# Holding back a clearing, shortening a software pipeline, and loading expert rows ahead of expert weights in a one-core adaLN block

## The edit

Three places are touched. The clearing writes wait for the last parts of x and xT. In attention, `turn` and `measure` of a block run one turn sooner (n-4), `turn_back` too (n-5), `logits` two turns sooner (n-5) and at the end of a turn, the choice, the count and the scatter two turns sooner; the loop is two turns shorter. The addition of the projection to bufA moves ahead of the scores' transpose on VectorE, and the keeping of logits to the end of its turn. In the experts, rows are issued four seats ahead of weights, and the weights and the scaled outputs have four buffers instead of three.

```diff
             blank = t["con"][...]
+            sp.wait_ge(x_late, 16)
+            sp.wait_ge(xT_late, 16)
             for k in range(SLOTS // BLANK):
                 sp.dma_start(rows[k], blank[:, k % NBLANK, :]).then_inc(cleared, 16)
...
 (score)
-                wait(pe, raw_kept, c - 5)
-                wait(pe, back_kept, c - 6)
-                wait(pe, logit_ready, c - 7)
-                wait(pe, ranked, (c - 8) // 2)
+                wait(pe, raw_kept, c - 4)
+                wait(pe, back_kept, c - 5)
+                wait(pe, logit_ready, c - 5)
+                wait(pe, ranked, (c - 6) // 2)
...
 (TensorE's loop)
-            for n in range(NBLK + 8):
+            for n in range(NBLK + 6):
                 if n < NBLK:
                     score(n)
                 if n + 1 < NBLK:
                     project_in(n + 1)
-                if 0 <= (c := n - 7) < NBLK:
-                    logits(c)
                 if 0 <= (c := n - 5) < NBLK:
+                    turn_back(c)
+                if 0 <= (c := n - 4) < NBLK:
                     turn(c)
-                if 0 <= (c := n - 6) < NBLK:
-                    turn_back(c)
-                if n >= 9 and n % 2 == 1:
-                    count((n - 9) // 2)
+                if n >= 7 and n % 2 == 1:
+                    count((n - 7) // 2)
                 if 0 <= (c := n - 2) < NBLK:
                     average(c)
+                if 0 <= (c := n - 5) < NBLK:
+                    logits(c)
                 if 0 <= (c := n - 3) < NBLK:
                     project_out(c)
...
 (GpSimd)
-                if not 0 <= n - 9 < 2 * NBATCH:
+                if not 0 <= n - 7 < 2 * NBATCH:
...
 (ScalarE)
                 if 0 <= (c := n - 5) < NBLK:
+                    keep_back(c)
+                if 0 <= (c := n - 4) < NBLK:
                     keep_raw(c)
-                if 0 <= (c := n - 6) < NBLK:
-                    keep_back(c)
-                if 0 <= (c := n - 5) < NBLK:
                     root(c)
...
 (VectorE: ot, then)
+                if 0 <= (c := n - 4) < NBLK:
+                    dve.wait_ge(projected, c + 1)
+                    nc.vector.tensor_tensor(ha, psP[:], ha, ALU.add).then_inc(added, 1)
 (the transpose and the maxima of the scores, then)
-                if 0 <= (c := n - 5) < NBLK:
+                if 0 <= (c := n - 4) < NBLK:
                     measure(c)
-                if 0 <= (c := n - 7) < NBLK:
-                    keep_logits(c)
-                if n >= 9 and n % 2 == 1:
-                    place((n - 9) // 2)
-                (the addition to bufA of block n - 4)
+                if n >= 7 and n % 2 == 1:
+                    place((n - 7) // 2)
                 (the transpose pT of block n - 1)
+                if 0 <= (c := n - 4) < NBLK:
+                    normalise(c)
                 if 0 <= (c := n - 5) < NBLK:
-                    normalise(c)
-                if n >= 8 and n % 2 == 0:
-                    choose((n - 8) // 2)
+                    keep_logits(c)
+                if n >= 6 and n % 2 == 0:
+                    choose((n - 6) // 2)
...
 (experts)
-    NX, NW, NY = 6, 3, 3
+    NX, NW, NY, LEAD = 6, 4, 4, 4
...
-            for c in range(N):
-                (expert, seat)
-                wait(sp, turned, c - NX + 1)
-                wait(sp, weight_ready, c - NX + 1)
-                (rows of c)
-                wait(sp, made, c - NW + 1)
-                (weights of c)
+            for n in range(N + LEAD):
+                if (c := n) < N:
+                    wait(sp, turned, c - NX + 1)
+                    wait(sp, weight_ready, c - NX + 1)
+                    (rows of c)
+                if (c := n - LEAD) >= 0:
+                    wait(sp, made, c - NW + 1)
+                    (weights of c)
```

More of the change, by code:

```diff
@@ L1024, in turn @@
                 pe.wait_ge(added, c + 1)
-                wait(pe, turned, min(c + 6, NBLK))
+                wait(pe, turned, min(c + 5, NBLK))
                 wait(pe, raw_kept, c)
@@ L1033, in turn_back @@
                 pe.wait_ge(normed, c + 1)
-                wait(pe, turned, min(c + 7, NBLK))
+                wait(pe, turned, min(c + 6, NBLK))
                 wait(pe, back_kept, c)
@@ L1042, in logits @@
                 pe.wait_ge(back_kept, c + 1)
-                wait(pe, turned, min(c + 8, NBLK))
+                wait(pe, turned, min(c + 6, NBLK))
                 wait(pe, logit_ready, c)
@@ L1050, in count @@
                 pe.wait_ge(picked, q + 1)
-                wait(pe, turned, min(2 * q + 10, NBLK))
+                wait(pe, turned, min(2 * q + 8, NBLK))
                 wait(pe, ranked, q)
@@ L1093, in scatter @@
             def scatter(n):
-                if not 0 <= n - 9 < 2 * NBATCH:
+                if not 0 <= n - 7 < 2 * NBATCH:
                     return
-                q, k = divmod(n - 9, 2)
+                q, k = divmod(n - 7, 2)
                 pool.wait_ge(routed, 2 * q + k + 1)
@@ L1111, in _ @@
                 scatter(c)
-            for n in range(NBLK, NBLK + 9):
+            for n in range(NBLK, NBLK + 7):
                 scatter(n)
@@ L1180, in _ @@
                 if 0 <= (c := n - 5) < NBLK:
+                    keep_back(c)
+                if 0 <= (c := n - 4) < NBLK:
                     keep_raw(c)
-                if 0 <= (c := n - 6) < NBLK:
-                    keep_back(c)
-                if 0 <= (c := n - 5) < NBLK:
                     root(c)
-                if n >= 8 and n % 2 == 0:
-                    act.wait_ge(delta_made, (n - 8) // 2 + 1)
+                if n >= 7 and n % 2 == 1:
+                    act.wait_ge(delta_made, (n - 7) // 2 + 1)
                     nc.scalar.activation(ew[:], ew[:], ACT.Exp).then_inc(ew_ready, 1)
@@ L1330, in _ @@
                                             ALU.mult).then_inc(ot_ready, 1)
+                if 0 <= (c := n - 4) < NBLK:
+                    dve.wait_ge(projected, c + 1)
+                    ha = E.bufA[:, c * BT:(c + 1) * BT]
+                    nc.vector.tensor_tensor(ha, psP[:], ha, ALU.add).then_inc(added, 1)
                 if n < NBLK:
@@ L1393, in _ @@
         def _(sp):
-            for c in range(N):
-                expert = sp.value_load(E.expert_no[0:1, c:c + 1], min_val=0, max_val=NE - 1)
-                seat = sp.value_load(E.first_seat[0:1, c:c + 1], min_val=0, max_val=SLOTS // SEAT - 1)
-                wait(sp, turned, c - NX + 1)
-                wait(sp, weight_ready, c - NX + 1)
-                sp.dma_start(xr[c % NX][:], src[:, bass.ds(seat, 1), :, :]).then_inc(x_in[c % NX], 16)
-                wait(sp, made, c - NW + 1)
-                sp.dma_start(w1[c % NW][:], t["w1"][:, bass.ds(expert, 1), :]).then_inc(w_in[c % NW], 16)
-                sp.dma_start(w2[c % NW][:], t["w2"][:, bass.ds(expert, 1), :, :]).then_inc(w_in[c % NW], 16)
+            for n in range(N + LEAD):
+                if (c := n) < N:
+                    seat = sp.value_load(E.first_seat[0:1, c:c + 1], min_val=0, max_val=SLOTS // SEAT - 1)
+                    wait(sp, turned, c - NX + 1)
+                    wait(sp, weight_ready, c - NX + 1)
+                    sp.dma_start(xr[c % NX][:], src[:, bass.ds(seat, 1), :, :]).then_inc(x_in[c % NX], 16)
+                if (c := n - LEAD) >= 0:
+                    expert = sp.value_load(E.expert_no[0:1, c:c + 1], min_val=0, max_val=NE - 1)
+                    wait(sp, made, c - NW + 1)
+                    sp.dma_start(w1[c % NW][:], t["w1"][:, bass.ds(expert, 1), :]).then_inc(w_in[c % NW], 16)
+                    sp.dma_start(w2[c % NW][:], t["w2"][:, bass.ds(expert, 1), :, :]).then_inc(w_in[c % NW], 16)
         @block.tensor
```

## The program it belongs to

```python
mod = (silu(c) @ wmod).reshape(32, 6, 1, 128)        # sa, ca, ga, sb, cb, gb
h = layernorm(x) * (1 + ca) + sa                     # x: 32 x 256 x 128
x = x + ga * ssm(h)                                  # selective scan over 256 steps, 256 channels x 16 states
h = layernorm(x) * (1 + cb) + sb
# the second half: attention over the axis of 32 (256 batches), 16 heads of 8, 8 KV heads, causal
hidden_after_attn = h + softmax(mask(q @ k / sqrt(8))) @ v @ proj.T
xn = layernorm(hidden_after_attn)                    # ln2
probs = softmax(xn @ router)                         # 8 experts, top 2, capacity 1.25
moe[token] += prob * (gelu(xn_e @ w1[e]) @ w2[e])    # ffn 512, 8192 tokens x 2
x = x + gb * (hidden_after_attn + moe)
```

## Where the time went without the edit

| what | value |
|---|---|
| median of 3 runs | 1506.69 us (1502.92 to 1507.92) |
| profiled execution | 1509.07 us, span 1507.3 us |
| TensorE matmul | 1210.2 us busy, 80% |
| VectorE | 1093.8 us, 73% |
| ScalarE | 810.7 us, 54% |
| GpSimd | 649.6 us, 43% |
| clearing writes | 74 of 528 KB |
| expert rows to landing | 2.6 us (71 loads) |
| expert weights to landing | 3.0 us (142 loads) |

### One profiled run, no edit

How to read it: one execution, slowest core, us unless ns; L and a number is a source line. 1 busy time by engine, 2 the same in 40 slices (tenths; PEclk the granted TensorE clock), 3 DMA queues, 4 the chain that set the end, 5 groups by cost and what they waited for, 6 DMA issues and landing times. The chain is left out here.

```text
span 1507.3 us, 23771 instructions
## 1 busy us (share of the span) xinstructions
PE 1210.2 (80%) x8626; PEld 743.3 (49%) x8626; DVE 1093.8 (73%) x1997; ACT 810.7 (54%) x1126; POOL 649.6 (43%) x610
## 2 busy tenths in 40 slices
PE   5599999999999998885568887875308888888868
PEld 2243434343434343324445565654207777777758
DVE  5499999999999999996926788784614444444423
ACT  3788888888888887535965555431002222222210
POOL 6454555555546151202223337765743444444430
PEclk9699999999999999997868999985559999999988
DMA  9999000000000000000000001111124555555538
GB/s 352 303 325 320 23 0 0 0 1 0 0 0 1 0 1 0 0 0 0 1 2 3 3 3 37 39 49 40 52 86 133 173 178 174 171 169 176 174 111 325
DMA packets 68757, 129.24 MB, mean 86 GB/s; under 512 B 10784, under 2 KB 29376, under 8 KB 68256
## 3 DMA queue, kind: packets, MB, share of 16 engines
q1 hardware_dynamic: 57696, 105.54, 22.0%
q0 software_dynamic: 8640, 17.97, 3.4%
q10 hardware_dynamic: 2304, 4.20, 0.7%
HBM read 105.52 MB, written 62.16 MB: 111 GB/s over the span
## 5 line engine op out<-in xcount | busy, mean ns | idle before, releaser
L722 DVE TENSOR_TENSOR_SCAN g<-a,w 128x1024 f32<-128x1024 f32 x256 | 561.0, 2262 | 17.2 <-ACT a L455 12.9
L326 PE MATMUL yp<-g,diag_cb 128*128 128x512 f32 x1024 | 481.6, 609 | 40.5 <-DVE g L722 39.2
L326 PEld LDWEIGHTS yp<-g,diag_cb 128*128 128x128 f32 x1024 | 185.2, 191 | 326.1 <-issue 225.6
L455 ACT ACTIVATE a<-dt,A 128x1024 f32<-128x1024 f32 x256 | 287.8, 1147 | 107.3 <-DVE g L722 106.8
L1500 POOL DMA_INDIRECT sums<-eyo,etoken x142 | 136.3, 960 | 211.2 <-DVE eyo L1481 189.0
L1445 ACT ACTIVATE ehid<-e_pH 128x512 f32<-128x512 f32 x142 | 84.8, 597 | 250.0 <-PE e_pH L1418 250.0
L1481 DVE TENSOR_SCALAR eyo<-e_pY,eweight 128x128 f32<-128x128 f32 x142 | 43.3, 346 | 165.4 <-PE e_pY L1427 165.4
L556 POOL TENSOR_TENSOR u<-u,tap 128x1024 f32<-128x1024 f32 x42 | 99.2, 2361 | 129.8 <-ACT tap L406 125.9
L1099 POOL DMA_INDIRECT slots<-rows,idx x128 | 124.6, 973 | 52.7 <-issue 36.4
L1427 PEld LDWEIGHTS e_pY<-w,ehid 128*128 128x128 f32 x1136 | 140.0, 194 | 3.9
L1427 PE MATMUL e_pY<-w,ehid 128*128 128x128 f32 x1136 | 140.0, 277 | 0.0
(11 more groups left out here) (222 smaller groups left out, 1847.2 us busy)
## 6 DMA issues: line engine op xcount, KB each, us to landing
slots<-in_con SPq DMA_DIRECT2D x74, 528.0 KB, 18.7
w<-in_w SPq DMA_DIRECT2D x142, 256.0 KB, 3.0
exr<-slots SPq DMA_DIRECT2D x71, 132.0 KB, 2.6
bufH<-sums SPq DMA_DIRECT2D x8, 512.0 KB, 10.8
bufA<-sums SPq DMA_DIRECT2D x8, 512.0 KB, 12.0
out<-cfo ACTq DMA_DIRECT2D x16, 256.0 KB, 5.6
bufH<-in_x SPq DMA_DIRECT2D x1, 3072.0 KB, 13.5
bufX<-in_xT SPq DMA_DIRECT2D x1, 3072.0 KB, 20.6
```

Of the source, the lines that this page charges most:

```text
L326: i = nc.tensor.matmul(yp[h][:, q * CH:(q + 1) * CH], E.diag_cb[:, h, n, :], g_[j % G_RING][:, q * CH:(q + 1) * CH], start=(n == 0), stop= ...
L455: nc.scalar.activation(a[j_ring(g, j)][:], dt[g % 2][:, h, :], ACT.Exp, scale=E.A[:, h, n:n + 1]).then_inc(decay_ready, 1)
L722: nc.vector.tensor_tensor_scan(g_[j % G_RING][:], a[j_ring(g, j)][:], w[:], 0.0, ALU.mult, ALU.add).then_inc(scanned, 1)
```

## Measured

Run time went down by 3.8%.

The changed kernel takes 1447.99 us (median of 4 runs, 1445.43 to 1449.25) against 1505.26 us for the kernel before in the same comparison: a ratio of 0.9617, 95% interval 0.9594 to 0.964, or 57.3 us less. The profiled execution took 1447.07 us, with a span of 1445.3 us.

What follows compares the result with a forecast made beforehand. The prediction took TensorE, waiting for rows, to set the experts' pace and GpSimd's scatters to set attention's end. It summed 1506.7 - 48 (experts) - 13 (attention) - 0 (clearing) = 1445.7 us, predicting 1446 us, range 1424 to 1470.

Steps and rivals of the forecast that it cites:

- experts' term: Expert stage: TensorE's waits for rows while it runs, 51.2 us, mostly go; gain 48 us.
- attention's: Attention: two scatter turns fewer at the end, 20 us, less 7 us for norm and routing; gain 13 us.
- no new limit: Expert stage: DMA engines go from 0.56 to 0.65 busy with the same bytes, so nothing new limits it.
- the half of the change that the prediction named first: Expert stage: rows go four seats ahead instead of behind the previous seat's weights; part of the 48 us gain.
- The first weights behind five loads of rows: Start of the expert stage: the first weights stand behind five loads of rows, about 3 us.
- the shorter tail: Attention's end, set by GpSimd: two scatter turns of about 10.2 us fall away, 20 us.
- even: Attention's blocks: scores waiting for late logits balance the addition to bufA no longer holding the projection; 0 us net.
- The strongest rival of the prediction: Seats stay load-bound; about 3 us of scores bare behind logits in 11 turns; 1520 us; slower given 0.03.
- the 7 us for routing work in more turns: Attention: second norm and routing enter two block turns that did without them, costing an estimated 7 us.
- The clearing: no gain: Clearing, 30 to 60 us: DMA engines are full, but the waits read there are on engines, not x; gain 0.

## Review

### Why the time was predicted right, and which of its reasons were not

**The sum: 1446 us predicted, 1448 us measured.** The prediction took 48 us off for the experts, 13 us for attention and nothing for the clearing. The new expert stage put into the kernel before by itself gave 47.2 us, the new attention by itself 4.5 us (0.5 to 7.8). So the experts' term was met, attention's was three times too large, and 5.6 us of the whole gain of 57.3 us belong to neither part by itself.

**The main cause is that in the expert stage the loads of rows are no longer held behind the loads of weights.** A seat is 256 rows of one expert; TensorE does three steps for it, `turn` on the rows, then `widen` and `narrow` with the two weights, and the SyncE queue loads rows and weights. TensorE's waits for rows fell from 87.1 us to 26.9 us, and what is left lies at the start of the stage. The change does two things there, and either one does most of it alone: with nothing but a fourth weight buffer the kernel before takes 1443.9 us against 1504.92 us, 61.0 us less; with nothing but the rows issued four seats ahead it takes 1462.61 us against 1503.89 us, 41.3 us less.

**The size of the experts' term was in part luck.** The prediction counted the idle time: 87.1 us of waits for rows, 35.9 of it before the first seat, so 51.2 us to be had, of which it took 48; it saw "no new limit". Two errors stand against each other there. The wait was worth more than its idle time: four weight and output buffers with the old order of the loads gave 61.8 us. And there is a new limit: with the rows four seats ahead added to those buffers the gain is only 47.2 us, and TensorE now waits for weights, 9.4 us in the changed kernel. So the half of the change that the prediction named first is the weaker one, and beside four buffers it costs 14.6 us (1442.12 us without it, 1456.72 us with it).

The queue's own waits show how it works. SyncE's waits from 1130 to 1400 us, first of the kernel before (times, longest us):

```profile
SPq L1401 <- PE e_pY L1427: 113.5, 57, 6.3
```

SyncE stands at the weights of a seat until the `narrow` of an older seat, which frees their buffer, has ended, and the rows of the next seat are issued only behind it. The issues of the kernel before, in order of time:

```profile
1253.70 0.33 SPq L1401 DMA_DIRECT2D w<-in_w  x1
1254.13 0.38 SPq L1402 DMA_DIRECT2D w<-in_w  x1
1255.86 0.38 SPq L1399 DMA_DIRECT2D exr<-slots  x1
```

and the matmuls that needed those rows, with TensorE's idle time ahead of them in brackets:

```profile
1253.90 0.44 PE L1410 MATMUL e_pX<-con,exr 128*128 128x128 f32 x2 [0.37 <-DMA exr<-slots]
...
1255.91 1.95 PE L1427 MATMUL e_pY<-w,ehid 128*128 128x128 f32 x16
1260.16 0.44 PE L1410 MATMUL e_pX<-con,exr 128*128 128x128 f32 x2 [2.31 <-DMA exr<-slots]
```

The rows go out 2.16 us after the first of the weights. TensorE is ready for them 1.99 us later (it starts at 1260.16 us after 2.31 us of idle time), sooner than the 2.6 us that such a load takes to land in the median. The seat that began at 1253.90 us takes 6.26 us in this way, while a seat without a wait lasts 3.73 us: 2.53 us more, for 2.31 us of idle time. The Trainium skill says in "DMA: Bandwidth & Descriptors", section "Anatomy of one DMA — SWDGE (gpsimd) path", that DMA engines do not wait on semaphores and that any such wait happens on the issuing sequencer before dispatch. The trace agrees for these loads of SyncE: the wait of 113.5 us is on the queue's own list. A fourth buffer lets the weights wait for a `narrow` one seat older, so weights and the rows behind them both go out a seat sooner. The queue still stands at that line, 60.1 us in 61 waits with four weight buffers and nothing else changed, but behind the first seats TensorE no longer waits for a load and the seats follow 3.73 us apart.

With rows four seats ahead the same queue waits for something else. The same list and stretch in the changed kernel:

```profile
SPq L108 <- DVE eweight L1472: 66.6, 63, 3.9
SPq L1404 <- PE e_pY L1430: 6.5, 3, 2.2
```

The rows need a free row buffer of six, and that comes free when VectorE has read the weighting of an earlier seat (L1472). The weights stand behind those rows; on that line the queue waited only 6.5 us for their own buffer. Issues of the changed kernel, then its matmuls:

```profile
1225.32 0.39 SPq L1400 DMA_DIRECT2D exr<-slots  x1
1226.53 0.34 SPq L1404 DMA_DIRECT2D w<-in_w  x1
1226.97 0.38 SPq L1405 DMA_DIRECT2D w<-in_w  x1
```

```profile
1225.76 1.50 PE L1430 MATMUL e_pY<-w,ehid 128*128 128x128 f32 x12
1227.10 0.38 PE L1413 MATMUL e_pX<-con,exr 128*128 128x128 f32 x2
1227.32 1.89 PE L1421 MATMUL e_pH<-exT,w 128*128 128x256 f32 x8
1229.05 1.95 PE L1430 MATMUL e_pY<-w,ehid 128*128 128x128 f32 x16
1230.83 0.38 PE L1413 MATMUL e_pX<-con,exr 128*128 128x128 f32 x2
1231.61 1.99 PE L1421 MATMUL e_pH<-exT,w 128*128 128x256 f32 x8 [0.40 <-DMA w<-in_w]
```

The weights issued at 1226.97 us are first used at 1231.61 us, 4.64 us later. The median load lands in 3.1 us, but a late one now holds a seat: most often every fourth to sixth seat starts 4.0 to 5.0 us after the one before instead of 3.73 us. From the first `turn` to the start of combine the stage took 296.0 us in the changed kernel and 286.0 us with four buffers and the old order. Whether a shorter lead or more row buffers would take this cost away was not tried.

**The first weights behind five loads of rows, about 3 us: right.** The prediction expected the start of the stage to be that much later. From the first `turn` to the first `widen` it took 7.2 us (1115.4 to 1122.6) against 4.8 us before (1123.5 to 1128.3).

**Attention: the shorter tail was right in kind, the blocks were not "even".** Attention works on 16 blocks of tokens, one a turn, and GpSimd scatters the rows of a block turns later, so the last scatters are a tail behind the last block. The prediction took 20 us for two scatter turns at the end, gave 7 us back for routing work in two more block turns, and counted the rest as even, on the ground that scores now wait for logits kept last in the turn but the projection no longer waits for the addition. The tail became 28.3 us shorter, more than the two turns: GpSimd also waited 7.7 us less for the indices of its scatter. Its waits in the tail, first before (994.5 to 1123.5 us), then changed (1014.7 to 1115.4 us):

```profile
POOL slots L1099 <- DVE idx L1280: 11.8, 3, 5.1
```

```profile
POOL slots L1101 <- DVE idx L1281: 4.1, 2, 2.6
```

But the last scores came 20.2 us later, because TensorE waited 27.2 us, in 10 waits, for those logits. A turn of the changed kernel (TensorE's matmuls in order of time):

```profile
984.22 1.06 PE L1048 MATMUL psL<-rw,xnT 128*128 128x8 f32 x8
985.14 1.97 PE L1021 MATMUL psP<-ot,wpz 128*128 128x256 f32 x8
991.39 1.87 PE L991 MATMUL psL<-maskb,identb 128*128 128x512 bf16 x4 [4.29 <-DVE r_logit L1237]
993.19 3.69 PE L996 MATMUL psL<-q,kd 32*128 32x64 f32 x64
```

The logits are made at 985 us, but VectorE reads them only after the transpose pT and the norm, at 990.96 us. Then the scores run, and VectorE idles 4.61 us for them:

```profile
989.97 1.07 DVE L1232 TENSOR_SCALAR rows<-rows,o_mv,o_rstd 128x128 f32<-128x128 f32 x4
990.96 0.18 DVE L1237 TENSOR_TENSOR r_logit<-psL,lb 128x32 f32<-128x32 f32 x1
...
996.95 2.32 DVE L1340 STREAM_TRANSPOSE sc<-psL 128x2048 f32<-128x2048 f32 x1 [4.61 <-PE psL L996]
```

Making and keeping the logits sooner in the turn took the changed kernel from 1447.99 to 1428.6 us. So the step that failed in attention is "even": it left out this wait, which cost 19.4 us, and VectorE was not full. The strongest rival of the prediction named the mechanism (scores bare behind the logits), priced at 3 us in each of 11 turns, 33 us. In the trace VectorE idled for it in 5 of the 10 turns, 1.99, 4.07 and three times 4.61 us, 19.9 us in all; in the others its choice of experts covers the scores. With the logits sooner the blocks took 210.8 us from the first scores turned to the last, against 213.7 us before and 234.5 us in the changed kernel, so the 7 us for routing work in more turns do not show.

**The clearing: no gain, as predicted, but only read from traces.** It was not run alone. Attention begins at 780.8 to 785.8 us in the kernels with the old clearing and at 780.2 and 784.1 us in the two with the new one. The late loads of x and xT, behind which the clearing now waits, did not land sooner: 15.8 and 22.6 us after their issue, against 13.5 and 20.6 us before. The two parts tried alone add up to 51.7 us of the 57.3 us; whether the other 5.6 us belong to the clearing, to the parts acting together or to the spread of the runs stays open.

### What to carry to other kernels

A queue that issues several streams in program order makes each wait hold every load behind it; look at the queue's own waits, and from each wait count the slack of every load behind it. Try one more place for the buffer it waits for before reordering the streams: here a fourth weight buffer gave 61.0 us in the expert stage and issuing rows four seats ahead 41.3 us, and the two together less than the buffer, since the reordering put a wait for a row buffer ahead of the weights. When a stage of a software pipeline is moved nearer, check what it does at the very end of its turn: a small copy that frees a shared PSUM tile belongs ahead of the long work on that engine, not behind it; here that was worth 19.4 us. A sum that comes out right says little about its reasons, so the parts of a change are worth running apart.

### What was not expected of the hardware

The wait of attention's scores for the logits cost more than its own length. In one such turn TensorE was busy 0.12 of 4.40 us, and then worked at a granted clock of 0.50 (1.2 of 2.4 GHz) for the scores. Stretches of the changed kernel:

```profile
987.00:991.40 4.40, 0.12 (x2) 0.04 (x2) 4.29 (x10) 1.64 (x2) 3.23 (x4) 0.99 0.11 38
991.40:997.00 5.60, 5.60 (x70) 4.08 (x72) 0.99 (x3) 0.00 (x0) 4.38 (x5) 0.50 0.18 57
```

The masks and scores of that turn took 1.87 and 3.69 us; a turn later, after an idle time of 1.86 us at a granted clock of 1.00, they took 1.02 and 2.01 us:

```profile
1009.26 1.02 PE L991 MATMUL psL<-maskb,identb 128*128 128x512 bf16 x4 [1.86 <-DVE r_logit L1237]
1010.22 2.01 PE L996 MATMUL psL<-q,kd 32*128 32x64 f32 x64
```

So a wait of 4.29 us in the middle of a dense stretch added about 2.5 us (1.87 + 3.69 - 1.02 - 2.01) on the path to the next transpose. The shorter wait did not always go free. In another turn of the same kernel, after an idle time of 1.91 us, the masks took 1.02 us but the scores 3.12 us, at a granted clock of 0.61 from 936.0 to 939.2 us:

```profile
935.06 1.02 PE L991 MATMUL psL<-maskb,identb 128*128 128x512 bf16 x4 [1.91 <-DVE r_logit L1237]
936.01 3.12 PE L996 MATMUL psL<-q,kd 32*128 32x64 f32 x64
```

What sets the two apart was not looked for.
